# A graph network's first relational layer: 15 instead of 12 of 26 edge columns picked by matmul, and turned by threes

## The diff under test

In the first relational layer 15 columns of a chunk are picked (three groups of 5) instead of 12 (two groups of 6), so that 11 instead of 14 are gathered. The picked columns are turned in five blocks of three instead of four blocks of three, and the order on TensorE becomes: turn block b, then multiply block b-1. The three groups need a PSUM bank more (0, 1, 4), which held the product of the node features with the root matrix (bank 4 on). So in both relational layers ScalarE copies this product to SBUF (`root_rows`) right after it is made, TensorE waits for the copy, and VectorE adds it from SBUF in one instruction at the layer's end. The second layer's picks are the same in number (9 in three groups).

```diff
-PICK["rgcn1"] = (12, 2)
+PICK["rgcn1"] = (15, 3)
 PICK["rgcn2"] = (9, 3)
+TURN = 3
+BLOCKS1, BLOCKS2 = RP // TURN, PICK["rgcn2"][0] // TURN
...
-            return [(g, CH - m + g * per, per, (2 if STAGES[st][2] == "mlp" else 0) + g) for g in range(groups)]
+            banks = {"plain": range(groups), "mlp": (2, 3), "weighted": [b for b in (0, 1, 2, 4) if b != 2 or C32[st]]}[STAGES[st][2]]
+            return [(g, CH - m + g * per, per, banks[g]) for g in range(groups)]
...
+                act.wait_ge(dense_done, d + 1)
+                _, width, bank = DENSE[d][1][0]
+                for t0, num, piece in dense_all(bank, width):
+                    nc.scalar.activation(root_rows[:, t0 * width:(t0 + num) * width].rearrange("p (t c) -> p t c", c=width), piece,
+                                         ACT.Copy).then_inc(root_out, 1)
...
                     pe.wait_ge(y_taken, base + -(-NT // per))
+                    pe.wait_ge(root_out, roots_out(d))
...
-                        for b in range(4):
-                            pe.wait_ge(spread, k * 2 + (b // 2 + 1))
-                            if not known(k) or k * 4 + b >= 2:
-                                pe.wait_ge(turned_out, k * 4 + (b - 1))
-                            for j in range(RP // 4):
-                                mm = nc.tensor.transpose(ps[:, 2 + b % 2, j * P:(j + 1) * P], by_rel[s][:, RP // 4 * b + j, :], ident[:, :])
-                            mm.then_inc(turned, 1)
-                            if b % 2 == 0:
-                                continue
-                            for c in (b - 1, b):
-                                pe.wait_ge(turned_out, k * 4 + (c + 1))
-                                if c == 0 and (not known(k) or k >= 2):
+                        for b in range(BLOCKS1 + 1):
+                            if b < BLOCKS1:
+                                at_ = (s + b) % 2
+                                pe.wait_ge(spread, k * 3 + ((TURN * b + TURN - 1) // 5 + 1))
+                                if not known(k) or k * BLOCKS1 + b >= 2:
+                                    pe.wait_ge(turned_out, k * BLOCKS1 + (b - 1))
+                                for j in range(TURN):
+                                    mm = nc.tensor.transpose(ps[:, 2 + at_, j * P:(j + 1) * P], by_rel[s][:, TURN * b + j, :], ident[:, :])
+                                mm.then_inc(turned, 1)
+                            if b:
+                                at_ = (s + b - 1) % 2
+                                pe.wait_ge(turned_out, k * BLOCKS1 + b)
+                                if b == 1 and (not known(k) or k >= 2):
                                     pe.wait_ge(edges_taken, k - 1)
-                                for j in range(RP // 4):
-                                    u = RP // 4 * c + j
-                                    mm = nc.tensor.matmul(ps[:, 6 + s, u * 32:(u + 1) * 32], by_relT[c % 2][:, j * P:(j + 1) * P], RW1k[:, :],
+                                for j in range(TURN):
+                                    u = TURN * (b - 1) + j
+                                    mm = nc.tensor.matmul(ps[:, 6 + s, u * 32:(u + 1) * 32], by_relT[at_][:, j * P:(j + 1) * P], RW1k[:, :],
                                                           start=True, stop=True)
                                 mm.then_inc(edge_made, 1)
...
+            def add_root(d, y, width):
+
+                dve.wait_ge(root_out, roots_out(d))
+                step(v.tensor_tensor(y, y, root_rows[:, 0:NT * width].rearrange("p (t c) -> p t c", c=width), ALU.add))
...
-                add_dense(7, a, 4, 32)
+                add_root(7, a, 32)
...
-                add_dense(8, a, 4, 16)
+                add_root(8, a, 16)
```

More of the change, by code:

```diff
@@ L244, in build @@
         agg = carve(P, NT, 32)
+        tmp_at = at[0]
         tmp = carve(NP, NT, 48)
-        turned_at = at[0]
         featT = carve(48, N)
@@ L250, in build @@
         rest_ = at[0]
-        at[0] = turned_at
+        at[0] = tmp_at
         by_rel = [carve(P, RP, REL * 16) for _ in range(2)]
@@ L257, in build @@
         at[0] = shared
-        by_relT = [carve(REL * 16, RP // 4 * P) for _ in range(2)]
+        by_relT = [carve(REL * 16, TURN * P) for _ in range(2)]
         at[0] = shared
-        wideT = [carve(32, 3 * P) for _ in range(2)]
+        wideT = [carve(32, TURN * P) for _ in range(2)]
         assert at[0] <= shared + 3 * 2 * CC
@@ L264, in build @@
         at[0] = rest_
+        root_rows = carve(NP, NT * 32)
         stat = sb("stat", [NP, 4, NT]); stat3 = sb("stat3", [1, 1])
@@ L373, in build @@
         relhot_made = sem("relhot_made"); relhot_stored = sem("relhot_stored"); relhot_loaded = sem("relhot_loaded")
-        spread = sem("spread"); turned = sem("turned"); turned_out = sem("turned_out")
+        spread = sem("spread"); turned = sem("turned"); root_out = sem("root_out"); turned_out = sem("turned_out")
         edge_made = sem("edge_made"); edges_taken = sem("edges_taken")
@@ L436, in dense_all, with roots_out @@
                 yield t0, n, ps[0:NP, bank + t0 // per, 0:n * width].rearrange("p (t c) -> p t c", c=width)
+        def roots_out(d):
+            return sum(len(list(dense_all(bank, width))) for i in range(7, d + 1) for _, width, bank in DENSE[i][1])
         block = ctx.enter_context(nc.Block())
@@ L446, in gather_base @@
             return [16 * cols * (HALF + 1), 16 * cols * HALF]
+        C32 = [PICK_C.get(name, C) == 32 for name, C, _ in STAGES]
         def pick_groups(st):
@@ L936, in _ @@
                         .then_inc(y_taken, 1)
+                act.wait_ge(dense_done, d + 1)
[3 more added lines that the diff above has]
+                                         ACT.Copy).then_inc(root_out, 1)
                 if n == 0:
                     def turn_out(k, s):
-                        for b in range(4):
-                            act.wait_ge(turned, k * 4 + (b + 1))
-                            if not known(k) or k * 4 + b >= 2:
-                                act.wait_ge(edge_made, k * 4 + (b - 1))
-                            nc.scalar.activation(by_relT[b % 2], ps[:, 2 + b % 2, 0:RP // 4 * P], ACT.Copy).then_inc(turned_out, 1)
+                        for b in range(BLOCKS1):
+                            at_ = (s + b) % 2
+                            act.wait_ge(turned, k * BLOCKS1 + (b + 1))
+                            if not known(k) or k * BLOCKS1 + b >= 2:
+                                act.wait_ge(edge_made, k * BLOCKS1 + (b - 1))
+                            nc.scalar.activation(by_relT[at_], ps[:, 2 + at_, 0:TURN * P], ACT.Copy).then_inc(turned_out, 1)
                     over_chunks(act, turn_out)
@@ L949, in turn_out2 @@
                     def turn_out2(k, s):
-                        for g in range(3):
+                        for g in range(BLOCKS2):
                             at_ = (s + g) % 2
[L952 to L955, removed]
+                            act.wait_ge(turned2, k * BLOCKS2 + (g + 1))
+                            if not known(k) or k * BLOCKS2 + g >= 2:
+                                act.wait_ge(edge_made2, k * BLOCKS2 + (g - 1))
+                            nc.scalar.activation(wideT[at_], ps[0:32, 3 + 2 * at_, 0:TURN * P], ACT.Copy).then_inc(turned2_out, 1)
                     over_chunks(act, turn_out2)
@@ L1225, in by_relation2 @@
                     def by_relation2(k, s):
-                        wide = rows[s].rearrange("p a b -> p (a b)")[:, CH * C:CH * C + 9 * 32].rearrange("p (u c) -> p u c", c=32)
-                        for b in range(4):
-                            if b < 3:
+                        wide = rows[s].rearrange("p a b -> p (a b)")[:, CH * C:CH * C + PICK[name][0] * 32].rearrange("p (u c) -> p u c", c=32)
+                        for b in range(BLOCKS2 + 1):
+                            if b < BLOCKS2:
                                 at_ = (s + b) % 2
[L1231 to L1235, removed]
+                                pe.wait_ge(kept_rows, k * BLOCKS2 + (groups_before(st) + b + 1))
+                                if not known(k) or k * BLOCKS2 + b >= 2:
+                                    pe.wait_ge(turned2_out, k * BLOCKS2 + (b - 1))
+                                for j in range(TURN):
+                                    mm = nc.tensor.transpose(ps[0:32, 3 + 2 * at_, j * P:(j + 1) * P], wide[:, TURN * b + j, :], ident[:, :])
                                 mm.then_inc(turned2, 1)
@@ L1238, in by_relation2 @@
                                 at_ = (s + b - 1) % 2
[L1239 to L1242, removed]
+                                pe.wait_ge(turned2_out, k * BLOCKS2 + b)
+                                if not known(k) or k * BLOCKS2 + b - 1 >= 2:
+                                    pe.wait_ge(sifted, k * BLOCKS2 + (b - 2))
+                                for j in range(TURN):
```

(20 more changed lines are left out.)

## The program it belongs to

```python
def _rgcn_layer(x, src, dst, edge_type, W, root, bias):
    out = x @ root + bias
    x_src = x[src]
    for r in range(W.shape[0]):                      # 8 relations
        mask = (edge_type == r).astype(x.dtype)
        s = segment_sum(x_src * mask[:, None], dst, num_segments=n)
        cnt = segment_sum(mask, dst, num_segments=n)
        agg = s / clip(cnt, 1.0)[:, None]
        out = out + agg @ W[r]
    return out

h = relu(_rgcn_layer(x, src, dst, edge_type, W1, root1, b1))   # 16 -> 32 channels
h = _rgcn_layer(h, src, dst, edge_type, W2, root2, b2)         # 32 -> 16 channels
```

## Baseline

| | before |
|---|---|
| median of 3 runs | 7878.25 us |
| profiled execution | 7869.92 us |
| span in its profile | 7868.1 us |
| TensorE (PE) busy, share of span | 83% |
| VectorE (DVE) | 77% |
| GpSimd (POOL) | 70% |
| ScalarE (ACT) | 39% |
| mean granted TensorE clock | 0.893 of full |

### One profiled run, no edit

How to read it: one execution, slowest core, us unless ns; L and a number is a source line. 1 busy time by engine, 2 the same in 40 slices (tenths; PEclk the granted TensorE clock), 3 DMA queues, 4 the chain that set the end, 5 groups by cost and what they waited for, 6 DMA issues and landing times.

```text
span 7868.1 us, 156006 instructions
## 1 busy us (share of the span) xinstructions
PE 6505.0 (83%) x55617; PEld 4629.9 (59%) x55617; DVE 6086.4 (77%) x10167; ACT 3038.7 (39%) x4196; POOL 5505.5 (70%) x5155
## 2 busy tenths in 40 slices
PE   0998898899899989998998788677768888888884
PEld 0665798677677767776776777666633333333331
DVE  8443587788688868896888566455559999999998
ACT  1565001688678858886886100000001111111112
POOL 1777577677677767776776677677767777777773
PEclk9999899899899989998999666678879999999896
DMA  4554222333333333332333212211114444444444
GB/s 147 153 156 140 51 69 62 95 109 109 89 99 109 109 87 110 109 108 80 109 109 94 58 52 54 44 30 30 30 48 169 176 170 163 163 178 174 163 163 160
DMA packets 361612, 851.83 MB, mean 108 GB/s; under 512 B 172677, under 2 KB 277035, under 8 KB 324455
## 3 DMA queue, kind: packets, MB, share of 16 engines
q1 hardware_dynamic: 201463, 733.09, 26.2%
q0 software_dynamic: 155520, 63.68, 6.2%
q10 hardware_dynamic: 4464, 52.82, 1.6%
HBM read 393.05 MB, written 456.18 MB: 108 GB/s over the span
## 4 chain that ended last, share of the span: by engine, by line
DVE 23%; issue 22%; POOL 19%; ACT 15%; PE 13%; DMA 6%; DVEq 1%; ACTq 1%; SPq 0%; POOLq 0%
POOL arena L727 17%; PE ps L1087 7%; ACT arena L832 5%; ACT arena L827 5%; DVE arena L1859 5%; DVE arena L1893 4%; DMA arena<-pick_index 4%; ACT ps L900 4%; PE ps L1129 3%; DVE arena L1907 3%; POOL arena L740 2%; DVE arena L1884 2%; ACT arena L895 1%; DVE arena L1690 1%; PE ps L1034 1%
## 5 line engine op out<-in xcount | busy, mean ns | idle before, releaser
L727 POOL DMA_INDIRECT arena<-table,index x2759 | 2728.3, 989 | 990.9 <-issue 812.0
L1087 PEld LDWEIGHTS ps<-arena 128*128 128x128 bf16 x40920 | 2130.8, 103 | 333.1 <-issue 89.5
L1087 PE MATMUL ps<-arena 128*128 128x80 bf16 (+1 forms) x40920 | 2231.7, 216 | 109.4 <-DVE arena L1555 80.9
L1129 PE MATMUL ps<-kW3s,arena 128*128 128x256 f32 x6448 | 1816.2, 405 | 111.4 <-ACT ps L900 61.0
L763 POOL DMA_INDIRECT arena<-table,index x806 | 1423.1, 1766 | 275.4 <-issue 240.9
L1129 PEld LDWEIGHTS ps<-kW3s,arena 128*128 128x128 f32 x6448 | 1095.7, 190 | 433.4 <-ACT ps L900 188.7
L1690 DVE TENSOR_TENSOR arena<-ps,arena 128x512 f32<-128x512 f32 x1612 | 1096.6, 686 | 240.3 <-PE ps L1129 237.4
L727 POOL DMA_INDIRECT arena<-rel,index x961 | 1008.6, 1050 | 350.2 <-issue 280.9
L827 ACT ACTIVATE arena<-arena,neg_lanes 128x1280 bf16<-128x1280 f16 x620 | 837.3, 1352 | 1017.3 <-DMA arena<-pick_index 979.2
L1274 PE MATMUL ps<-arena 128*128 128x512 f32 x1612 | 856.3, 689 | 323.8 <-DVE arena L1848 281.0
L1697 DVE TENSOR_REDUCE arena<-arena 128x32 f32<-128x512 f32 x1612 | 1081.5, 677 | 0.0
(11 more groups left out here) (306 smaller groups left out, 5725.8 us busy)
## 6 DMA issues: line engine op xcount, KB each, us to landing
arena<-h_dram SPq DMA_DIRECT2D x124, 1664.0 KB
sum_rows<-arena SPq DMA_DIRECT2D x62, 3328.0 KB, 11.2
peak_rows<-arena SPq DMA_DIRECT2D x62, 1664.0 KB, 12.8
arena<-table,index POOLq DMA_INDIRECT x3565, 5.7
h_dram<-arena ACTq DMA_DIRECT2D x31, 1664.0 KB
arena<-pick_index SPq DMA_DIRECT2D x124, 320.0 KB
sums<-arena SPq DMA_DIRECT2D x186, 208.0 KB
sums<-arena SPq DMA_DIRECT2D x62, 416.0 KB
```

Of the source, the lines that this page charges most:

```text
L727: nc.gpsimd.indirect_dma_start(r[:, u * C:(u + 1) * C], None, tables[st], bass.IndirectOffsetOnAxis(index[:, s, u:u + 1], 0))\
L1087: mm = nc.tensor.matmul(to, hot[s][:, near, c * P:(c + 1) * P], part[:, near, :], start=(near == 0 and q == 0), stop=(near == NEAR - 1 and ...
L1129: m = nc.tensor.matmul(ps[:, b, j * CC:(j + 1) * CC], h2s[s][:, (2 * i + j) * P:(2 * i + j + 1) * P], kW3s[:, :], start=False, stop=(j == ...
```

## Expected

Bound per first-layer chunk: between GpSimd's 16.5 us (TensorE warm) and TensorE's 19.2 us (cold), taken as 17.7 us instead of 20.1; 31 x 2.4 = 75 us saved gives 7804 us, range 7772 to 7850.

## Measured

New time over old: 0.995, so faster.

| | before | after |
|---|---|---|
| median | 7878.25 us (7870.47 to 7886.98, 5 runs) | 7838.29 us (7836.45 to 7841.82, 5 runs) |
| span of the profiled execution | 7868.1 us | 7837.0 us |
| segmented scans of the layer, first to last start | 4402.4 to 5004.3 us | 4411.9 to 4970.4 us |
| one chunk (the difference / 30) | 20.06 us | 18.62 us |

The ratio is 0.995, 95% interval [0.9938, 0.9961]: 40 us less. The layer's scans alone span 43.4 us less. Its first scan starts 9.5 us later in the trace of the kernel after. That is a difference between executions and not the change: a trace of the kernel before with three gathers left out has it at 4411.2 us too. The second relational layer's 31 scans span 664.3 us before and 664.4 us after.

The account below looks back on a forecast made before the run.

Parts of the forecast that it names:

- GpSimd sets the pace before: First relational layer: 14 indirect gathers a chunk fill 19.9 of 20.1 us; VectorE waits 6.2 us a chunk for gathered rows.
- At most GpSimd's 16.5 us a chunk holds, if the clock stays up: First relational layer after the change: 11 gathers need an estimated 16.5 us of GpSimd, the chunk time if TensorE stays warm.
- If every chunk starts cold, TensorE takes 19.2 us: First relational layer: TensorE's clock at 0.5 for 12.6 us of each chunk, then 6.6 us more, 19.2 us in all.
- 12.9 us at full clock: TensorE's work in a first-layer chunk, counted at full clock: 10.3 us before the change, 12.9 after.
- the missing idle keeps it warm: First relational layer: without idle TensorE's clock stays up and GpSimd's 16.5 us holds; 17.7 us was taken between this and 19.2.
- the wait for the spread: First relational layer before the change: TensorE waits 3.4 us a chunk for the spread rows from VectorE.
- A quarter more TensorE work: First relational layer: a quarter more picking, spreading and turning; TensorE's 17.0 us a chunk would become 21.3 at the unchanged clock.
- the rival of 7915 us: First relational layer: clock unchanged, TensorE bounds at 21.3 us a chunk, 31 x 1.2 us lost; slower by over 0.2%: 0.05.
- The root product's copy: Each relational layer: one or two microseconds of ScalarE before TensorE goes on, about as much saved in the adds.

## Review

### Why the prediction was right on the direction and on what set the pace before, and too high on the gain

It forecast 7804 us, 75 us less; 7838 us and 40 us less were measured, inside its range of 7772 to 7850.

**The main cause, outright.** The change takes three of 14 indirect gathers a chunk off GpSimd, which had set the pace of the first relational layer; a chunk fell from 20.06 to 18.62 us, 31 times. Taking three gathers out of the kernel before, and adding nothing, gave 7835 us against 7877: the same gain. Putting back 12 picked and 14 gathered columns, with everything else of the change kept, gave 7877 us against 7880: no gain. The gain stopped at 40 us because a loop of TensorE and VectorE then set the pace: TensorE idles 1.9 us a chunk for VectorE's spread, and in 24 of 29 chunks it then ran at half clock for 9.7 us. With the idle filled the clock stayed up and the kernel took 7757 us.

**"GpSimd sets the pace before": right.** VectorE had waited 179 us in 600 us for gathered rows and waits 0.0 us for them in 540 us after.

**"At most GpSimd's 16.5 us a chunk holds, if the clock stays up": right, and nearly exact.** It was 11 gathers of 1.24 us, 2.4 us of longer ones and 0.5 us. With TensorE's idle filled the clock stood at 1.00 and a chunk took 15.90 us; with more than half of it taken away by reordering VectorE it took 15.94 us; in both GpSimd had almost no idle time but its 0.3 us of issue. The Trainium skill, page "Perfetto Trace Analysis", section "GPSIMD Engine Instruction", advises to time GpSimd by the spacing of starts and not by the reported span; the trace agrees, with spans of 0.94 us at a spacing of 1.25 us, which is why 0.3 us of issue belongs in each gather's price.

**"If every chunk starts cold, TensorE takes 19.2 us": near, in part by luck.** The chunks in which the clock fell took 19.5 us on average. The work itself was well sized: 12.9 us at full clock forecast, and about 12.8 us found in these chunks (9.7 us at half clock and 7.9 us at full). But the sum had 12.6 us at half clock where 9.7 us were measured, and no idle where 1.9 us were measured, and the two errors nearly cancel.

**The step that failed: 17.7 us, halfway between the cold and the warm chunk, because "the missing idle keeps it warm" about half of the time.** Idle did shrink, from 3.5 to 1.9 us a chunk, but it was not missing, and 1.9 us was still followed by the half clock (0.50, the 1.2 GHz level) in 24 of 29 chunks. With that share the prediction's own two bounds, 16.5 and 19.2 us, would have given 18.7 us; 18.62 us were measured, though the warm chunks took 15.1 us and not 16.5. So the saving was 1.44 us a chunk and not 2.4. In one such chunk TensorE had 0.17 us of work in a 2 us stretch at clock 1.00, and 2 us later it was busy at 0.50 until the middle of the next picks. The proof that the clock held back the gain is the run that did more work: nine transposes more a chunk, laid in that gap, held the clock at 1.00 (2.4 GHz) over 300 us and made the kernel 81 us faster, 7757 us. The Trainium skill, page "TensorE: Matmul & The Clock Gate", section "HAM oscillation — how this bites in real kernels", describes a kernel in which every burst after a wait starts at the half rate. This case's trace agrees in that the half clock follows the wait, in 24 of 29 chunks; it differs in that the burst starts at 1.00 and falls to 0.50 about 1 to 2.5 us into it.

**What the prediction did not look for: why TensorE idles.** It took the wait for the spread as slack that GpSimd's pace leaves, to vanish when TensorE becomes the bound. It is a link of a loop instead. VectorE masks group g+1, which needs TensorE's picks of that group, before it reduces and spreads group g; the second of three spreads is therefore ready 2.3 us after the last pick, and TensorE needs it to go on. The loop was there before the change: with three gathers left out of the kernel before and no work added, a chunk took 18.30 us, not the 16.5 us forecast for GpSimd, and TensorE still waited 2.8 us of it. With each group spread right behind its mask the idle fell to 0.8 us, the mean clock rose to 0.87 and the kernel took 7765 us, 73 us less than with the look-ahead. The regular idle stretch, made by the order in VectorE's program, and the half clock after it held back the gain, not the amount of work on any engine: the same work in another order came down to GpSimd's pace.

**"A quarter more TensorE work": its cost was small, as the rival of 7915 us did not allow.** That rival, the case for a slower kernel, multiplied 17.0 us by 1.25 at an unchanged clock. TensorE's busy time a chunk went from 16.4 to 16.8 us only, since less idle raised the mean clock from 0.69 to 0.80. With 11 gathers and 12 picked columns in the new order the kernel took 7820 us, so the three columns cost about 18 us. The new order of turning gave about 15 us of that back: the old order with 11 gathers took 7835 us. Both rest on differences of 15 to 18 us between ratios whose intervals overlap, though the chunk times (18.62, 17.79 and 18.30 us) say the same.

**Is GpSimd still a bound after?** No: with 7 gathers instead of 11 the kernel took 7835 us, against 7838.

**The root product's copy** was forecast at one or two microseconds a layer with as much saved. In the first layer ScalarE's copies took 0.90 us; kept alone, with the new order, their effect could not be told from zero. What the adds saved was not measured.

What stays open is what decides whether the clock falls: idle stretches of 1.65 to 2.21 us were followed by a fall in 24 of 29 chunks, one of 1.96 us by a fall and another of 1.96 us by none, and 1.30 plus 0.33 us in the run with the filler by none in 300 us. Whether the old kernel gains from the same two remedies was not tried, nor both of them together.

### What to carry to other kernels

When one engine is relieved, ask for the next loop and not only for the next engine's busy time: read who waits for whom, and in what order an engine's program takes its waits. A look-ahead that puts a wait for new data in front of finished work can cost more than it hides. Where TensorE idles shortly and regularly, price the idle with the half clock that follows it, and try a filler: here about 1.0 us of useless transposes a chunk was worth 2.7 us a chunk.

### What the runs showed of the hardware that was not expected

An idle stretch of 1.9 us, in an engine busy 90% of the time, was enough in 24 of 29 chunks for the granted clock to fall from 1.00 to 0.50, and the fall came 1 to 2.5 us later, when TensorE was at work again; it had not been expected below the 4 us gaps of the kernel before. Within one trace a chunk took 19.5 us with the fall and 15.1 us without. fp32 transposes as filler kept the clock up: 1.00 over 300 us with 12 transposes in place of 3, 0.80 without. A higher mean clock (0.80 for 0.69) cut the price of added work: 25% more of it raised TensorE's busy time by 0.4 us in 16.4.
